# A four-stage transformer layer on one core: first inputs of the expert stage fetched in other rounds, part of the last x tile copied on chip

## The chip, the cores and the metric

The kernel runs on one core of one Trainium2 chip. The metric is the device time of one execution in microseconds (us); the time before is the median of three runs. The core has the engines PE (TensorE, matrix products and transposes), DVE (VectorE), ACT (ScalarE), POOL (GpSimd) and SP (SyncE, which here only issues DMAs), each with its own instruction queue in order. All of them meet at barriers between the four blocks of the program.

## The reference, cut to what matters

Sixteen sequences of 256 tokens with 512 features run through four residual steps:

```
x = x + tanh(g_xattn[0]) * retention(layernorm(x), ctx)        # step 1
x = x + tanh(g_ffn[0])   * bitlinear_ffn(layernorm(x))         # step 2, hidden 2048
x = x + tanh(g_xattn[1]) * long_conv(ctx, ctx, layernorm(x))   # step 3
x = x + tanh(g_ffn[1])   * experts(layernorm(x))               # step 4, 6 routed + 1 shared
```

Step 2 quantizes each row to whole numbers ahead of both of its products, with a gelu between them. Step 3 is a causal convolution along the feature axis, done as products with Toeplitz blocks. What matters for the change is the place between steps 2 and 3, where x (called x2) leaves one stage and enters the next.

## The kernel before, in words

**Four blocks** follow one another: `setup_block`, `scores_block` (scores and gates of all tokens, quantized weights), `attn_block` (steps 1 and 2 from the scores on) and `experts_block` (steps 3 and 4). A block starts on every engine when all engines have finished the block before.

**The attention block** works on eight chunks (0 to 7) of 512 tokens, each of four row tiles (0 to 3) of 128 tokens. A row tile of step 2 goes: first product `mm1` (L925), gelu on ACT (L691), largest value on DVE, rounding on ACT, conversion `ahq` to bf16 on DVE (L829), a DMA transpose `turn_h` issued by SP (L560), the second product `mm2` on PE (L933, 16 matmuls), `residual` on DVE (L835, into the tile `ax2`), and `store` by SP (L582) to the DRAM tensor x2. `mm2` of a row waits for the transpose of that row and for the residual of the row before, because there is one PSUM bank for it. The order on each engine is a list written out by hand, round by round; SP's rounds run from -2 to 9. In SP's round i stand transposes and stores of chunks i-1 and i-2, the transposes `turn_y` (L554) of chunk i and i-1, and loads of the chunks to come: `load_x` (L548), `load_v` (L539) and `load_gate` (L543), 1 MB each.

**Early loads.** Three tiles that the attention block no longer needs at its end (`o`, `stage`, `gate`) take the first inputs of the expert block while attention still runs. In round 7 SP issues `fetch_context` (L564, 1 MB into `stage`), `fetch_constants` (L569 to L572, 704 KB into `gate`) and `fetch_x` (L578, three loads of 256 KB into `o`). `fetch_x` stands at the end of round 7, right ahead of the transposes of rows 2 and 3 of chunk 6 that open round 8. The rows of a tile of x2 for the expert block are cut out of DRAM so:

```
dram["x2"].rearrange("(j b g r) d -> g j b r d", j=TJ, b=4, g=NCH)[q, j]
```

with b = 4 sequences of r = 32 rows each: group 0 takes the first 32 tokens of every sequence. Tile 3 of group 0 needs 32 rows of each of sequences 12 to 15, of which 12 and 13 lie in chunk 6 and 14 and 15 in chunk 7 (rows 0 to 31 of its row tiles 0 and 2).

**End of the attention block.** SP waits at L965 until every store of x2 has landed and the early loads are in. Then comes the barrier.

**Start of the expert block.** `load_first` (L1072 to L1076) loads x tile 3 of group 0 from DRAM (256 KB), the routing weights `wroute` (16 KB) and `skipD` (16 KB). DVE starts with `norm_stats` (L1524, four tiles of x, waits for all of x), then waits for the two constants, writes `gb` (L1667), waits for ACT's two setup copies `e_bd` and `e_wr` (L1396, L1397), makes their low parts (L1669, L1670) and goes on with `add_skip` (L1540). ACT starts with the wait for the two constants, the two setup copies, then `cut_t` (L1341, waits for `add_skip`), `keys` (L1334, L1335), `norm_x` (L1314), `read_x2T` (L1319). PE starts with transposes of x (L1843). There is no work of the expert products (step 4) yet: group 0 first runs its convolution alone (until about 810 us).

Of the kernel before, what the change touches and what calls it, by code (L numbers as in the profile page):

```python
# [18 lines left out]
P = 128  # L19
B, S, D = 16, 256, 512  # L20
KT = D // P
HEADS = 4
CH = 512
NCH = B * S // CH
TJ = CH // P
HID = 2048
HT = HID // P
START = 1
# [103 lines left out]
def scores_block(nc, ctx, dram, keep):  # L132
# [6 lines left out]
    sb = lambda n, s, d=F32: st.enter_context(nc.sbuf_tensor(n, s, d))  # L139
    sem = lambda n: ctx.enter_context(nc.semaphore(n))  # L140
    x = keep["stage"]
# [3 lines left out]
    c_hi, c_lo = sb("c_hi", [P, KT, CH], F32R), sb("c_lo", [P, KT, CH], F32R)  # L145
    q_hi, q_lo = sb("q_hi", [P, HEADS, CH], F32R), sb("q_lo", [P, HEADS, CH], F32R)
    gate, val = keep["gate"], keep["o"]
    raw = [sb("raw_w1", [P, HID]), sb("raw_w2", [P, HID])]
    zeros = sb("zeros", [P, CH], F32R)
    ones = sb("ones_f32", [P, P])  # L150
    stats = sb("stats", [P, TJ, 6])
# [316 lines left out]
def attn_block(nc, ctx, dram, keep):  # L468
# [4 lines left out]
    sb = lambda n, s, d=F32: st.enter_context(nc.sbuf_tensor(n, s, d))  # L473
    sem = lambda n: ctx.enter_context(nc.semaphore("a_" + n))
    START = 2
# [5 lines left out]
    gate, o = keep["gate"], keep["o"]  # L481
    z = sb("az", [P, KT, CH])
    z_hi, z_lo = sb("az_hi", [P, KT, CH], F32R), sb("az_lo", [P, KT, CH], F32R)
    y = sb("ay", [P, TJ, D])
# [2 lines left out]
    h = sb("ah", [P, 2, HID])  # L487
    hq = sb("ahq", [P, 2, HID], BF16)
    hqT = sb("ahqT", [P, 2, HT, P], BF16)
    x2 = sb("ax2", [P, TJ, D])  # L490
    ostats, omv = sb("aostats", [P, 2, 6]), sb("aomv", [P, 2, 2])
    ove, orstd, oshift = (sb(n, [P, 2]) for n in ("aove", "aorstd", "aoshift"))
    stats, mv = sb("astats", [P, TJ, 6]), sb("amv", [P, TJ, 2])
# [12 lines left out]
         "oT_done og_done z_done zhi_done zlo_done wo_done x1_done stats_done mom_done scale_done "  # L506
         "y_done yg_done qs_done round_done yq_done h_done gelu_done "
         "hs_done hround_done hq_done mm2_done x2_done x2_out early_in consts_done dq2w_done shift_done").split())
    yT_in, hT_in = ([sem(f"{n}{b}") for b in range(2)] for n in ("yT_in", "hT_in"))
    x_v = dram["x"].rearrange("(c j p) d -> c p j d", j=TJ, p=P)  # L510
    x2_v = dram["x2"].rearrange("(c j p) d -> c j p d", j=TJ, p=P)
# [13 lines left out]
    def at(op, c, *which):  # L525

        if 0 <= c < NCH:
            op(c, *which)
# [3 lines left out]
    @block.sync  # L532
    def _(sp):
        def load_v(n):
            if n == 0:
                sp.sem_inc(v_in, 16)
            else:
                sp.wait_ge(vlo_done, START + n)
                sp.dma_start(keep["stage"][:], dram["vals"][n]).then_inc(v_in, 16)  # L539

        def load_gate(n):
            sp.wait_ge(z_done, START + 4 * n)
            sp.dma_start(gate[:], dram["gates"][n]).then_inc(gate_in, 16)  # L543

        def load_x(n):
            if n >= 2:
                sp.wait_ge(x2_done, START + 4 * (n - 1))
            sp.dma_start(x1(n), x_v[n]).then_inc(x_in, 16)  # L548

        def turn_y(q, a):  # L550
            sp.wait_ge(yq_done, START + 4 * q + 2 * a + 2)
            if q > 0:
                sp.wait_ge(h_done, 16 * (q - 1) + 4 * (2 * a + 2))
            sp.dma_start_transpose(yqT[:, 2 * a:2 * a + 2].rearrange("p j k n -> p (j k) n"),  # L554
                                   yq[:, 2 * a:2 * a + 2].rearrange("p j d -> p (j d)")).then_inc(yT_in[a], 16)

        def turn_h(c, j):
            sp.wait_ge(hq_done, START + 4 * c + j + 1)
            sp.wait_ge(mm2_done, START + 4 * c + j - 1)
            sp.dma_start_transpose(hqT[:, j % 2], hq[:, j % 2]).then_inc(hT_in[j % 2], 16)  # L560

        def fetch_context():
            sp.wait_ge(vlo_done, START + NCH)
            sp.dma_start(early(keep)[1], dram["ctxG"].rearrange("g (k p) n -> g p k n", p=P)[0]).then_inc(early_in, 16)  # L564

        def fetch_constants():
            rest = early(keep)[2]
            sp.wait_ge(z_done, START + 4 * NCH)
            sp.dma_start(rest[:, 0], dram["toep"][0]).then_inc(early_in, 16)  # L569
            sp.dma_start(rest[0:WROWS, 2], dram["bdown"]).then_inc(early_in, 16)  # L570
            sp.dma_start(rest[:, 1, 0:4 * 64], dram["below"]).then_inc(early_in, 16)
            sp.dma_start(rest[:, 1, 4 * 64:], dram["above"]).then_inc(early_in, 16)  # L572

        def fetch_x():
            sp.wait_ge(oT_done, 4 * NCH)
            sp.wait_ge(x2_out, START + 16 * TJ * (NCH - 2))
            for j in range(TJ - 1):
                sp.dma_start(early(keep)[0][:, j], x2_rows(dram, 0, j)).then_inc(early_in, 16)  # L578

        def store(c, j):  # L580
            sp.wait_ge(x2_done, START + 4 * c + j + 1)
            sp.dma_start(x2_v[c, j], x2[:, j]).then_inc(x2_out, 16)  # L582

        sp.sem_inc(x2_out, START)
        for i in range(-2, NCH + 2):
            at(turn_h, i - 2, 2)
            at(turn_h, i - 2, 3)
            at(store, i - 2, 0)
            at(turn_y, i - 1, 1)
            at(store, i - 2, 1)  # L590
            at(store, i - 2, 2)
            at(load_x, i)
            at(store, i - 2, 3)
            at(turn_h, i - 1, 0)
            at(load_v, i + 2)
            if i == NCH - 1:
                fetch_context()
            at(load_gate, i + 1)
            if i == NCH - 1:
                fetch_constants()  # L600
            at(turn_h, i - 1, 1)
            at(turn_y, i, 0)
            if i == NCH - 1:
                fetch_x()
        sp.wait_ge(x2_out, START + 16 * TJ * NCH)
        sp.wait_ge(early_in, 16 * (5 + TJ - 1))

    @block.gpsimd
    def _(pool):
# [358 lines left out]
def experts_block(nc, ctx, dram, keep):  # L968
# [9 lines left out]
    START = 2  # L978
# [4 lines left out]
    x, c, rest = early(keep)  # L983
# [16 lines left out]
    sg, sgw, hd = sb("sg", [P, CH]), rest[:, 3], rest[:, 2]  # L1000
    lgT = sgw[0:16]
    hd_hi, hd_lo = sb("hd_hi", [P, 2, CH], F32R), sb("hd_lo", [P, 2, CH], F32R)
    y = sb("y", [P, KT, CH])
    bd_raw, bd = hd[0:WROWS], sb("bd", [WROWS, D], F32R)
    wr_raw, wr = xnat[:, 0:KT, 0:8], sb("wr", [P, KT, 16], F32R)

# [47 lines left out]
    def _(sp):  # L1054
# [13 lines left out]

        def load_first():

            sp.sem_inc(x_in, 16 * (TJ - 1))
            sp.dma_start(x[:, TJ - 1], x2_rows(dram, 0, TJ - 1)).then_inc(x_in, 16)  # L1072
            sp.sem_inc(c_in, 16)
            sp.sem_inc(t_in, 16)
            sp.dma_start(wr_raw, dram["wroute"]).then_inc(const_in, 16)
            sp.dma_start(skip[:], dram["skipD"]).then_inc(const_in, 16)  # L1076

        def load_x(q):
            if q == 0:
                load_first()  # L1080
                return
            sp.wait_ge(xq_done, START + 4 * q)
            sp.wait_ge(x2T_done, START + 2 * q)
            for j in range(TJ):
                sp.dma_start(x[:, j], x2_rows(dram, q, j)).then_inc(x_in, 16)

# [182 lines left out]
    def _(act):  # L1269
# [114 lines left out]
        def copy_x3(g, k):  # L1384

            act.wait_ge(x3_done, START + g + 1)
            act.wait_ge(y_out, START + 16 * g)
            if g == 0:
                act.wait_ge(gb_done, 1)
            nc.scalar.activation(y[:, k], x3T[:, k], ACT.Identity, bias=gb[:, k:k + 1]).then_inc(y_copied, 1)  # L1390

        for s in (silu_done, xq_done, x2T_done, ke_done, qe_done, xnat_done, y_copied):
# [612 lines left out]
def early(keep):  # L2005

    return keep["o"][:], keep["stage"][:], keep["gate"][:]


def x2_rows(dram, q, j):  # L2010

    return dram["x2"].rearrange("(j b g r) d -> g j b r d", j=TJ, b=4, g=NCH)[q, j]
# [9 lines left out]
def build(nc, dram):  # L2022
    with ExitStack() as ctx:
        sb = lambda n, s, d=F32: ctx.enter_context(nc.sbuf_tensor(n, s, d))
        keep = {"vecs": sb("vecs", [P, V_COLS]), "gains": sb("gains", [P, 4]), "ident": sb("ident", [P, P]),
                "identb": sb("identb", [P, P], BF16), "wmean": sb("wmean", [P, 2])}
        keep.update({"stage": sb("stage", [P, TJ, D]), "o": sb("o", [P, TJ, D]), "gate": sb("gate_held", [P, KT, CH])})
        attn = ctx.enter_context(ExitStack())
        at = lambda n, s, d=F32: attn.enter_context(nc.sbuf_tensor(n, s, d))
        keep.update({"at_hi": at("at_hi", [P, HEADS, CH], F32R), "at_lo": at("at_lo", [P, HEADS, CH], F32R),  # L2030
                     "wo_hi": at("wo_hi", [P, KT, D], F32R), "wo_lo": at("wo_lo", [P, KT, D], F32R),
                     "w1q": at("w1q", [P, KT, HID], BF16), "w2q": at("w2q", [P, HT, D], BF16), "gam": at("gam", [P, D])})
        sc = ctx.enter_context(ExitStack())
        at = lambda n, s, d=F32: sc.enter_context(nc.sbuf_tensor(n, s, d))
        keep.update({"wg_hi": at("wg_hi", [P, KT, D], F32R), "wg_lo": at("wg_lo", [P, KT, D], F32R),
                     "wh_hi": at("wh_hi", [P, HEADS, P], F32R), "wh_lo": at("wh_lo", [P, HEADS, P], F32R),
                     "g_hi": at("g_hi", [P, HEADS, P], F32R), "g_lo": at("g_lo", [P, HEADS, P], F32R),
                     "mask": at("mask", [P, HEADS, CH])})
        setup_block(nc, ctx, dram, keep)
        scores_block(nc, ctx, dram, keep)  # L2040
        sc.close()
        attn_block(nc, ctx, dram, keep)
        attn.close()
        experts_block(nc, ctx, dram, keep)
# [61 lines left out]
```

## Time and profile before

| | us |
|---|---|
| median of three runs | 2111.09 (2109.89 to 2111.77) |
| profiled execution, its own time | 2112.08 |
| its span, first to last instruction | 2110.3 |
| outside of the span | 1.78 |
| attention block ends, first DMA of the expert block | 689.35 |

Times in the profile count from the span's start. PE is busy for 93% of the span; the granted clock of PE is 0.967 of full in the mean, with the low stretches at the ramp between the attention and the expert block. A row of the timeline has start, duration, engine, line, operation, output<-inputs by tile name, how many instructions were merged, and in brackets how long the engine was idle before it and what ended that. SPq rows are SP issuing a DMA: the duration is how long SP was busy issuing, not the transfer.

### The profile page before, as it was taken

The page shows a single profiled execution, that of the slowest core. Times are in us where ns is not written, and L with a number is a line of the kernel's source. Part 1 is how long each engine was busy: PE and PEld are TensorE (multiplying, and loading weights), DVE is VectorE, ACT ScalarE, POOL GpSimd, SP SyncE. Part 2 cuts the span into 40 slices and gives each one's busy share as a digit, 9 for nine tenths or more (in the row PEclk, how much of TensorE's full clock was granted, in tenths as well). Part 3 has the DMA queues.
Part 4 walks back from the last instruction along what each step waited for, and adds up shares of the span by engine and source line. Part 5 has one row for each costly group of instructions (what it writes and reads, how often), then busy time and mean ns, then how long its engine had stood idle before and what let it go on. Part 6 is the DMA issues. An engine that isn't in the chain of part 4 may idle for free.

```text
span 2110.3 us, 28277 instructions
## 1 busy us (share of the span) xinstructions
PE 1955.2 (93%) x10162; PEld 1580.1 (75%) x10162; DVE 1493.0 (71%) x2223; ACT 1005.8 (48%) x1403; POOL 992.6 (47%) x759
## 2 busy tenths in 40 slices
PE   4999768999997467999999999999999999999998
PEld 3989755666653356888888888888888888888886
DVE  4776648888884595876876786786787687687422
ACT  3336427777674316426335435534633633743532
POOL 1110035444430224656666566566565666565464
PEclk9999979999999677999999999999999999999999
DMA  5666324556566022243242341432423424322421
GB/s 205 234 234 236 143 100 112 138 145 163 152 134 120 21 66 96 75 115 96 98 123 92 109 121 64 146 91 86 144 70 106 146 70 115 126 75 73 132 95 65
DMA packets 170031, 249.61 MB, mean 118 GB/s; under 512 B 91280, under 2 KB 92688, under 8 KB 163632
## 3 DMA queue, kind: packets, MB, share of 16 engines
q1 hardware_dynamic: 169616, 247.86, 38.2%
q8 instruction: 75, 1.23, 0.2%
q14 instruction: 52, 0.43, 0.1%
q10 hardware_dynamic: 288, 0.10, 0.0%
HBM read 193.26 MB, written 33.69 MB: 108 GB/s over the span
## 4 chain that ended last, share of the span: by engine, by line
PE 59%; DVE 4%; DMA 2%; issue 1%; SPq 1%; ACT 0%; POOL 0%; DVEq 0%; ACTq 0%
PE e_ps_u L54 5%; PE e_ps_u L56 5%; PE e_ps_u L55 5%; PE e_ps_out L54 5%; PE e_ps_out L55 5%; PE e_ps_out L56 5%; PE e_ps_g L54 4%; PE e_ps_g L56 4%; PE e_ps_g L55 4%; PE e_ps_m L54 3%; PE e_ps_m L55 3%; PE e_ps_m L56 3%; DMA e_dn_raw<-in_md 1%; DVE e_x3T L1581 1%; PE e_ps_m L1855 1%
## 5 line engine op out<-in xcount | busy, mean ns | idle before, releaser
L1165 POOL TENSOR_TENSOR e_gu_lo<-e_gu_raw,e_gu_hi 128x1024 fp32r<-128x1024 f32 (+1 forms) x128 | 285.3, 2231 | 176.7 <-ACT e_gu_hi L1278 176.7
L1581 DVE TENSOR_REDUCE e_x3T<-e_zp 128x128 f32<-128x1024 f32 x128 | 266.3, 2081 | 7.1 <-ACT e_y L1390 5.8
L1170 POOL TENSOR_TENSOR e_dn_lo<-e_dn_raw,e_dn_hi 128x512 fp32r<-128x512 f32 x128 | 180.3, 1411 | 118.5 <-ACT e_dn_hi L1284 117.6
L1186 POOL TENSOR_TENSOR e_kv_raw<-e_ke 128x512 f32<-128x512 f32 x128 | 146.2, 1142 | 131.8 <-DVE e_kv_lo L1549 122.3
L54 PE MATMUL e_ps_u<-e_xn_hi,e_gu_hi 128*128 128x512 f32 x512 | 205.9, 402 | 0.0
L54 PE MATMUL e_ps_out<-e_hd_hi,e_dn_hi 128*128 128x512 f32 x512 | 203.9, 398 | 0.0
L56 PE MATMUL e_ps_u<-e_xn_hi,e_gu_lo 128*128 128x512 f32 x512 | 202.3, 395 | 0.0
L55 PE MATMUL e_ps_u<-e_xn_lo,e_gu_hi 128*128 128x512 f32 x512 | 202.2, 395 | 0.0
L56 PE MATMUL e_ps_out<-e_hd_hi,e_dn_lo 128*128 128x512 f32 x512 | 202.0, 395 | 0.0
L55 PE MATMUL e_ps_out<-e_hd_lo,e_dn_hi 128*128 128x512 f32 x512 | 202.0, 394 | 0.0
L54 PE MATMUL e_ps_m<-e_kv_hi,e_t_hi 128*128 128x288 f32 x592 | 177.5, 300 | 17.5 <-DVE e_kv_lo L1549 10.7
L1519 DVE TENSOR_TENSOR e_hd_lo<-gate_held,e_hd_hi 128x512 fp32r<-128x512 f32 x128 | 145.0, 1133 | 68.3 <-ACT e_hd_hi L1308 68.1
L1177 POOL TENSOR_TENSOR gate_held<-e_sg,e_wb 128x512 f32<-128x512 f32 x96 | 138.3, 1441 | 115.3 <-ACT e_sg L1292 65.1
L1347 ACT ACTIVATE e_kv_hi<-e_kv_raw 128x576 fp32r<-128x576 f32 x128 | 85.9, 678 | 195.7 <-PE e_ps_m L56 92.5
L55 PE MATMUL e_ps_m<-e_kv_lo,e_t_hi 128*128 128x288 f32 x592 | 176.8, 299 | 0.0
L56 PE MATMUL e_ps_m<-e_kv_hi,e_t_lo 128*128 128x288 f32 x592 | 176.7, 299 | 0.0
L1565 DVE TENSOR_TENSOR e_zp<-e_ps_m,e_qe 128x512 f32<-128x512 f32 x120 | 82.7, 689 | 131.9 <-PE e_ps_m L56 131.7
L1284 ACT ACTIVATE e_dn_hi<-e_dn_raw 128x512 fp32r<-128x512 f32 x128 | 79.3, 626 | 179.4 <-PE e_ps_out L56 153.1
L1278 ACT ACTIVATE e_gu_hi<-e_gu_raw 128x1024 fp32r<-128x1024 f32 (+1 forms) x128 | 120.8, 944 | 78.1 <-issue 44.1
L54 PE MATMUL e_ps_g<-e_xn_hi,e_gu_hi 128*128 128x512 f32 x384 | 151.5, 394 | 0.0
L56 PE MATMUL e_ps_g<-e_xn_hi,e_gu_lo 128*128 128x512 f32 x384 | 151.4, 394 | 0.0
L55 PE MATMUL e_ps_g<-e_xn_lo,e_gu_hi 128*128 128x512 f32 x384 | 151.3, 394 | 0.0
(247 smaller groups left out, 5045.8 us busy)
## 6 DMA issues: line engine op xcount, KB each, us to landing
e_gu_raw<-in_mgu SPq DMA_DIRECT2D x96, 512.0 KB, 3.8
e_dn_raw<-in_md SPq DMA_DIRECT2D x128, 256.0 KB, 3.0
e_wb<-wts SPq DMA_DIRECT2D x8, 1536.0 KB, 7.4
stage<-in_x SPq DMA_DIRECT2D x8, 1024.0 KB, 6.8
c<-in_ctxT SPq DMA_DIRECT2D x8, 1024.0 KB, 5.8
raw_w<-in_w1T SPq DMA_DIRECT2D x8, 1024.0 KB, 4.8
raw_w<-in_w2T SPq DMA_DIRECT2D x8, 1024.0 KB, 7.4
gates<-gate_held SPq DMA_DIRECT2D x8, 1024.0 KB, 4.8
```

The lines of the kernel that those rows point to most:

```text
L54: nc.tensor.matmul(out, w_hi, x_hi, start=first, stop=False, skip_group_check=skip)
L55: nc.tensor.matmul(out, w_hi, x_lo, start=False, stop=False, skip_group_check=skip)
L56: return nc.tensor.matmul(out, w_lo, x_hi, start=False, stop=last, skip_group_check=skip)
L1165: nc.gpsimd.tensor_tensor(gu_lo[:, s % 2, a], gu_raw[:, s % 2, a], f32(gu_hi[:, s % 2, a]), ALU.subtract).then_inc(gulo_done, 1)
L1170: nc.gpsimd.tensor_tensor(dn_lo[:, s % 2], dn_raw[:, s % 2], f32(dn_hi[:, s % 2]), ALU.subtract).then_inc(dnlo_done, 1)
L1177: nc.gpsimd.tensor_tensor(sgw[:], sg[:], wb[:, (s - SHARED) // 2], ALU.mult).then_inc(sgw_done, 1)
L1186: nc.gpsimd.tensor_tensor(out[:, :, 0:32].rearrange("p b (d i) -> p b d i", i=CD), view(ke, m * B * EXT, (EXT, B), (0, 4), (1, CD)), view( ...
L1278: nc.scalar.activation(gu_hi[:, s % 2, a], gu_raw[:, s % 2, a], ACT.Copy).then_inc(guhi_done, 1)
L1347: nc.scalar.activation(kv_hi[:, u % KT], kv_raw[:, u % 2], ACT.Copy).then_inc(kvhi_done, 1)
L1519: nc.vector.tensor_tensor(hd_lo[:, s % 2], hd[:], f32(hd_hi[:, s % 2]), ALU.subtract).then_inc(hdlo_done, 1)
L1565: nc.vector.tensor_tensor(zv(68, (21, 4), (1, 8)), yv(0, (8, 4), (1, 8)), qv(0, (1, 4), (1, 8)), ALU.mult).then_inc(prod_done, 1)
L1581: nc.vector.tensor_reduce(x3T[:, lb].rearrange("p (b n) -> p b n", b=B)[:, :, hh * CD:(hh + 1) * CD], zv(5, (1, 8), (21, 8)), AX.X, ALU.ad ...
```

## The change

- The x2 tile of the attention block (`ax2`) becomes a tile `x2_held` that lives for the whole program. The second raw weight tile of the scores block and the output tile `y` of the expert block use the same memory.
- `fetch_context` moves from SP's round 7 to round 6.
- `fetch_x` moves from the end of round 7 to the end of round 8, and now also loads 32 rows each of sequences 12 and 13 into tile 3, as two DMAs, behind a wait for the stores of chunk 6.
- In round 9 two DMAs copy rows 0 to 31 of row tiles 0 and 2 of chunk 7 from `x2_held` into tile 3, on chip. The first stands behind the last two transposes and ahead of the first store, the second behind the second store.
- The attention block's end no longer waits for the stores of x2, only for the early loads. The waits for the stores go to `load_x` of the later groups and to ACT's first write of `y`.
- `load_first` no longer loads x tile 3.

```
@@ attn_block, sync engine @@
         def fetch_x():
             sp.wait_ge(oT_done, 4 * NCH)
             sp.wait_ge(x2_out, START + 16 * TJ * (NCH - 2))
             for j in range(TJ - 1):
                 sp.dma_start(early(keep)[0][:, j], x2_rows(dram, 0, j)).then_inc(early_in, 16)
+            sp.wait_ge(x2_out, START + 16 * TJ * (NCH - 1))
+            for b in range(2):
+                sp.dma_start(early(keep)[0][32 * b:32 * b + 32, TJ - 1], x2_rows(dram, 0, TJ - 1)[b]).then_inc(early_in, 16)
+
+        def copy_x(j):
+
+            b = 2 + j // 2
+            sp.wait_ge(x2_done, START + 4 * (NCH - 1) + j + 1)
+            sp.dma_start(early(keep)[0][32 * b:32 * b + 32, TJ - 1], x2[0:32, j]).then_inc(early_in, 16)
...
         for i in range(-2, NCH + 2):
             at(turn_h, i - 2, 2)
             at(turn_h, i - 2, 3)
+            if i == NCH + 1:
+                copy_x(0)
             at(store, i - 2, 0)
             at(turn_y, i - 1, 1)
             at(store, i - 2, 1)
+            if i == NCH + 1:
+                copy_x(2)
             at(store, i - 2, 2)
             at(load_x, i)
             at(store, i - 2, 3)
             at(turn_h, i - 1, 0)
             at(load_v, i + 2)
-            if i == NCH - 1:
+            if i == NCH - 2:
                 fetch_context()
             at(load_gate, i + 1)
             if i == NCH - 1:
                 fetch_constants()
             at(turn_h, i - 1, 1)
             at(turn_y, i, 0)
-            if i == NCH - 1:
+            if i == NCH:
                 fetch_x()
-        sp.wait_ge(x2_out, START + 16 * TJ * NCH)
-        sp.wait_ge(early_in, 16 * (5 + TJ - 1))
+        sp.wait_ge(early_in, 16 * (5 + TJ - 1 + 4))
@@ experts_block @@
-    y = sb("y", [P, KT, CH])
+    y = keep["x2"]
...
         def load_first():
-            sp.sem_inc(x_in, 16 * (TJ - 1))
-            sp.dma_start(x[:, TJ - 1], x2_rows(dram, 0, TJ - 1)).then_inc(x_in, 16)
+            sp.sem_inc(x_in, 16 * TJ)
...
             sp.wait_ge(xq_done, START + 4 * q)
             sp.wait_ge(x2T_done, START + 2 * q)
+            sp.wait_ge(keep["x2_out"], START + 16 * TJ * NCH)
...
             if g == 0:
                 act.wait_ge(gb_done, 1)
+                act.wait_ge(keep["x2_out"], START + 16 * TJ * NCH)
```

## Rows read from the trace of the kernel before

**Rows 1.** The page: its head line.

```profile
span 2110.3 us, 28277 instructions
```

**Rows 2.** The chain that ended last, 685 to 830 us: start, us, what.

```profile
689.35 5.49 DMA o<-x
694.86 2.48 DVE e_stats L1524 x4
698.11 0.72 DVE e_bd L1669
...
715.21 0.58 PE e_ps_m L54
```

**Rows 3.** Timeline of PE, the last second products of the attention block.

```profile
635.65 3.63 PE L925 MATMUL ps_h<-w1q,ayqT 128*128 128x512 bf16 x16
647.62 5.06 PE L933 MATMUL ps_y<-w2q,ahqT 128*128 128x512 bf16 x16 [8.34 <-DMA ahqT<-ahq]
...
672.30 3.61 PE L933 MATMUL ps_y<-w2q,ahqT 128*128 128x512 bf16 x16 [1.87 <-DMA ahqT<-ahq]
676.76 3.63 PE L933 MATMUL ps_y<-w2q,ahqT 128*128 128x512 bf16 x16 [0.85 <-DVE ax L835]
682.29 3.61 PE L933 MATMUL ps_y<-w2q,ahqT 128*128 128x512 bf16 x16 [1.90 <-DMA ahqT<-ahq]
```

**Rows 4.** Timeline of SP's DMA issues, 589 to 680 us.

```profile
590.46 2.78 SPq L560 DMA_TRANSPOSE ahqT<-ahq  x1
...
611.50 0.38 SPq L548 DMA_DIRECT2D ax<-in_x  x1
...
612.54 5.33 SPq L560 DMA_TRANSPOSE ahqT<-ahq  x1
...
633.88 1.83 SPq L578 DMA_DIRECT2D o<-x  x3
635.82 9.64 SPq L560 DMA_TRANSPOSE ahqT<-ahq  x1
...
635.82 11.58 SPq L560 DMA_TRANSPOSE ahqT<-ahq  x2
...
667.80 1.69 SPq L560 DMA_TRANSPOSE ahqT<-ahq  x1
```

**Rows 5.** Busy time by stretch; the last three columns: PEclk, DMA share, GB/s.

```profile
644.00:645.00 1.00, 0.00 (x0) 0.00 (x0) 0.00 (x0) 0.00 (x0) 0.00 (x0) 0.50 0.27 97
```

**Rows 6.** DMA issues: KB each, median us from issue to landing; then transposes alone.

```profile
x<-ax SPq DMA_DIRECT2D x32, 256.0 KB, 2.7
...
e_xnat<-in_wroute SPq DMA_DIRECT2D x1, 16.0 KB, 3.0
e_skip<-in_skipD SPq DMA_DIRECT2D x1, 16.0 KB, 4.4
...
DMA to landing us min/median/max: 4.2/4.4/11.7
```

**Rows 7.** Timeline of all engines across the end of the attention block.

```profile
679.82 7.22 SPq L582 DMA_DIRECT2D x<-ax  x4
...
685.94 0.75 DVE L835 SCALAR_TENSOR_TENSOR ax<-ps_y,adq,ax 128x512 f32<-128x512 f32 x1 [4.76 <-PE ps_y L933]
...
690.77 0.60 SPq L1076 DMA_DIRECT2D e_skip<-in_skipD  x1
...
695.21 0.63 ACT L1396 ACTIVATE e_bd<-gate_held 96x512 fp32r<-96x512 f32 x1 [19.04 <-DMA e_skip<-in_skipD]
695.75 0.21 ACT L1397 ACTIVATE e_wr<-e_xnat 128x32 fp32r<-128x32 f32 x1
...
698.98 0.35 DVE L1540 SCALAR_TENSOR_TENSOR gate_held<-ident,e_skip,gate_held 128x128 f32<-128x128 f32 x1
699.36 0.63 ACT L1341 ACTIVATE e_t_hi<-gate_held 128x512 fp32r<-128x512 f32 x1 [3.40 <-DVE gate_held L1540]
```

**Rows 8.** Waits of SP's queue: us in total, times, longest.

```profile
SPq L965 <- DMA x<-ax: 1.6, 1, 1.6
```

More of the change, by code:

```diff
@@ L147, in scores_block @@
     gate, val = keep["gate"], keep["o"]
-    raw = [sb("raw_w1", [P, HID]), sb("raw_w2", [P, HID])]
+    raw = [sb("raw_w1", [P, HID]), keep["x2"][:].rearrange("p j d -> p (j d)")]
     zeros = sb("zeros", [P, CH], F32R)
@@ L489, in attn_block @@
     hqT = sb("ahqT", [P, 2, HT, P], BF16)
-    x2 = sb("ax2", [P, TJ, D])
+    x2 = keep["x2"]
     ostats, omv = sb("aostats", [P, 2, 6]), sb("aomv", [P, 2, 2])
@@ L508, in attn_block @@
          "hs_done hround_done hq_done mm2_done x2_done x2_out early_in consts_done dq2w_done shift_done").split())
+    keep["x2_out"] = x2_out
     yT_in, hT_in = ([sem(f"{n}{b}") for b in range(2)] for n in ("yT_in", "hT_in"))
@@ L578, in fetch_x, with copy_x @@
                 sp.dma_start(early(keep)[0][:, j], x2_rows(dram, 0, j)).then_inc(early_in, 16)
+            sp.wait_ge(x2_out, START + 16 * TJ * (NCH - 1))
+            for b in range(2):
+                sp.dma_start(early(keep)[0][32 * b:32 * b + 32, TJ - 1], x2_rows(dram, 0, TJ - 1)[b]).then_inc(early_in, 16)
+        def copy_x(j):
+            b = 2 + j // 2
+            sp.wait_ge(x2_done, START + 4 * (NCH - 1) + j + 1)
+            sp.dma_start(early(keep)[0][32 * b:32 * b + 32, TJ - 1], x2[0:32, j]).then_inc(early_in, 16)
         def store(c, j):
@@ L587, in _ @@
             at(turn_h, i - 2, 3)
+            if i == NCH + 1:
+                copy_x(0)
             at(store, i - 2, 0)
@@ L590, in _ @@
             at(store, i - 2, 1)
+            if i == NCH + 1:
+                copy_x(2)
             at(store, i - 2, 2)
@@ L595, in _ @@
             at(load_v, i + 2)
-            if i == NCH - 1:
+            if i == NCH - 2:
                 fetch_context()
@@ L602, in _ @@
             at(turn_y, i, 0)
-            if i == NCH - 1:
+            if i == NCH:
                 fetch_x()
-        sp.wait_ge(x2_out, START + 16 * TJ * NCH)
-        sp.wait_ge(early_in, 16 * (5 + TJ - 1))
+        sp.wait_ge(early_in, 16 * (5 + TJ - 1 + 4))
     @block.gpsimd
@@ L1002, in experts_block @@
     hd_hi, hd_lo = sb("hd_hi", [P, 2, CH], F32R), sb("hd_lo", [P, 2, CH], F32R)
-    y = sb("y", [P, KT, CH])
+    y = keep["x2"]
     bd_raw, bd = hd[0:WROWS], sb("bd", [WROWS, D], F32R)
@@ L1069, in load_first @@
         def load_first():
-            sp.sem_inc(x_in, 16 * (TJ - 1))
-            sp.dma_start(x[:, TJ - 1], x2_rows(dram, 0, TJ - 1)).then_inc(x_in, 16)
+            sp.sem_inc(x_in, 16 * TJ)
             sp.sem_inc(c_in, 16)
@@ L1083, in load_x @@
             sp.wait_ge(x2T_done, START + 2 * q)
+            sp.wait_ge(keep["x2_out"], START + 16 * TJ * NCH)
             for j in range(TJ):
@@ L1389, in copy_x3 @@
                 act.wait_ge(gb_done, 1)
+                act.wait_ge(keep["x2_out"], START + 16 * TJ * NCH)
             nc.scalar.activation(y[:, k], x3T[:, k], ACT.Identity, bias=gb[:, k:k + 1]).then_inc(y_copied, 1)
@@ L2026, in build @@
                 "identb": sb("identb", [P, P], BF16), "wmean": sb("wmean", [P, 2])}
-        keep.update({"stage": sb("stage", [P, TJ, D]), "o": sb("o", [P, TJ, D]), "gate": sb("gate_held", [P, KT, CH])})
+        keep.update({"stage": sb("stage", [P, TJ, D]), "o": sb("o", [P, TJ, D]), "gate": sb("gate_held", [P, KT, CH]),
+                     "x2": sb("x2_held", [P, TJ, D])})
         attn = ctx.enter_context(ExitStack())
```

## The prediction

> **What bounds the kernel now.** I read the head of the page first: the span is 2110.3 us [rows 1]. The profiled execution took 2112.08 us, that is 1.78 outside of the span and 0.99 above the median of 2111.09. I make the sum against the profiled execution and take the same number of microseconds off the median. A measurement of this kernel can tell about 0.2% from no change, 4.2 us.
>
> Second, the chain of waits across the two blocks. It runs from the load of x tile 3 at the expert block's start (5.49 us) through DVE's statistics to the first convolution product at 715.21 [rows 2], each step on a semaphore of the one before. From there DVE, PE, ACT and POOL hand work to each other with no load that ends late, so I take everything behind the start of the expert block as rigid: what comes off ahead of it comes off the end.
>
> Third, PE at the attention block's end. There are two kinds of gap before the second products: one of 8.34 us at 647.62, the only large one, in which PE waited for a transpose, and small ones of 1.87, 0.85 and 1.90 us before the last three products [rows 3]. Fourth, SP's queue, to see why that transpose was late. A transpose takes SP 1.69 or 2.78 us to issue where no load stands just ahead, 5.33 behind a 1 MB load, and 9.64 behind the three x loads of `fetch_x` [rows 4]. Fifth, the stretches: in the middle of the gap the DMA engines are busy for 0.27 at 97 GB/s, and the granted clock of PE is down to 0.50 [rows 5], the lower of its two levels (1.2 GHz). A share of 0.27 is four of sixteen engines, at some 24 GB/s each. So the x loads run on four engines only, and the transpose behind them on the queue comes late.
>
> The Trainium skill has the reason ("DMA: Bandwidth & Descriptors", section "Why a DMA increments its semaphore by 16 and not by 1"): a DMA uses the largest number of engines up to 16 that divides the slowest dimension of both access patterns. The x rows are cut as 4 x 32 x 512, so four by that rule; the trace agrees with its share of 0.27.
>
> **The change part by part.**
>
> *A, the stall in round 8.* With `fetch_x` gone from the end of round 7, the transpose of row 2 of chunk 6 can be issued where the first load stood, at 633.88, and lands 4.4 later [rows 4, 6], at 638.3. PE is busy with first products until 639.28 [rows 3], so the gap goes: 8.34 us. The product behind it took 5.06 us where the others took 3.63, for the low clock: another 1.43. Sum 9.8. What is late next is nothing of the DMA: row 3's transpose follows with over 2 us to spare. Bounds: 0, if the gap has another cause, to 9.8.
>
> *B, the stall it makes in round 9.* `fetch_x` now follows the transpose of row 1 of chunk 7, whose issue ends at 669.49 [rows 4], and precedes the one of row 2. (Times of this paragraph are on the clock of before; A shifts them all.) In the trace the second product could start 13.74 us after the first x load was issued (633.88 to 647.62 [rows 3, 4]). The same distance from 669.55 gives 683.3. It started at 676.76, so 6.5 later. PE would have been idle for over 7 us since the product of 672.30, so it runs at the low clock again: +1.43. The last product then waits only for the residual (0.85) and no more for its own transpose (1.90): -1.0. SP is held for 9.64 us in the row 2 transpose and some 1.9 in row 3's (11.58 for both [rows 4]), which still lands ahead of need. B costs 6.9. Bounds: 0, if the transpose is not held, to 8.3, if the last product is at the low clock as well. The two loads of 32 rows (64 KB each) have no row. They lie on the same queue ahead of the same transpose. Lower bound nothing but SP's issue, hidden under the drain; upper bound 64 KB on one engine each, which at 24 GB/s is 2.7 us, 5.4 for both if they share it. I take nothing: nearest are the 128-row stores, whose 256 KB land in 2.7 us in all [rows 6].
>
> By the skill's rule above, 32 rows as the slowest dimension go to sixteen engines, which makes these loads cheap; by four engines, as the x rows show, both together would add some 1.3 us.
>
> *Context load, a round earlier.* It stands where `load_v` of a later chunk stood in the rounds before, with the same 1 MB ahead of the same transpose, and the second products of those rounds show no gap: nothing. If that cover is gone it costs what a transpose behind 1 MB costs, 5.33 instead of 1.7 to 2.8 [rows 4], some 3 us.
>
> *Copies on chip in round 9.* The first goes behind the transposes, its source being done long before; each copy costs SP a fraction of a microsecond, beside the last product. The second is queued behind the residual of row 2 with the stores of rows 2 and 3 behind it. It has some 4.5 us, the time of one product and one residual, to land before SP passes the last store. No copy within the chip is in the trace; the bounds are a store (2.7) and the x load (5.49) [rows 2, 6]; I take the store's, so it is hidden; at the other end it costs 1 us.
>
> *C, the wait for the last store.* SP waited 1.6 us at the block's end for it [rows 8]; now it does not. Gain 1.6. The store still lands ahead of the later loads that wait for it.
>
> *D, the constants.* The x load goes from the head of the block's queue, and `skipD` is then the second issue instead of the third: half of 1.42 us (689.35 to 690.77 [rows 2, 7]), 0.7. It landed at 695.21 [rows 7], right after the x load (694.84), 4.4 after its issue; the other load of its size lands in 3.0 [rows 6]. Without the x load on the queue I take 3.2. So constants are in 3.9 us after the start, not 5.86: gain 1.95 (0.7 to 2.15).
>
> *E, the statistics.* DVE could begin its low parts only at 698.11, when the statistics that began at 694.86 were done, 3.25 us [rows 2]; ACT had the setup copies ready at 695.96 [rows 7]. With x complete at the start, the statistics run while the constants are on their way, 3.25 within 3.9 us. The low parts then follow the setup copies: gain 2.05 (0, if something else holds DVE). Then come `add_skip`, `e_t_hi` and the chain as before.
>
> *Memory.* The shared tiles and the later waits for stores cost nothing: their conditions are met some hundred microseconds before.
>
> Sum: -9.8 + 6.9 - 1.6 - 1.95 - 2.05 = -8.5 us. On the profiled execution 2103.6, on the median **2102.6**.
>
> **The rivals.**
>
> 1. *Nothing is held in round 9*, since the x loads drain faster or the transpose slips past them. B is 0: 15.4 us faster, 2095.7. Against it: the identical sequence of loads and transpose held it for 9.64 us.
> 2. *The pieces are not cheap*: the two small loads go to one engine and add 5.4 us ahead of the transpose, gain 3.1, 2108.0, within 0.2%. For it: every 64 KB of x per engine took that time; against: stores of 128 rows, cut row by row, land 256 KB in 2.7 us [rows 6]. A rule of the skill speaks for it ("DMA: Bandwidth & Descriptors", section "Rules for kernel authors"): many small transfers should be joined to one large, below 64 KB it is mostly overhead. No run here shows that yet.
> 3. *The ramp does not give*: something else than x and constants holds the first instructions of the expert block, D and E are 0. Gain 4.5, 2106.6.
> 4. *Slower: the gap of round 8 is not the loads'*, but belongs to the transposes at that place. Then A is 0, while the loads add their stall at the end: -5.6 + 6.9, 2112.4. If they hold both last transposes (the second 9.64 too instead of 1.9), row 3's lands 10.5 late, B is 11.9 with the clock and the time 2117.4. It decides above B = 9.8. Against it: four busy engines during the whole gap [rows 5] and quick transposes wherever no load is ahead [rows 4].
>
> **How the numbers follow.** Forecast 60%, rival 1 10%, rival 2 12%, rival 3 10%, rival 4 8%. The range goes from 2097.5 (B at 1.8, between forecast and rival 1) to 2108.0 (rival 2) and leaves out rivals 1 and 4. The forecast alone has 2100 to 2105, from the bounds of B and D. Faster by over 0.2%: forecast, rival 1 and two thirds of rival 3, 0.76. Within 0.2%: rival 2, the rest of rival 3 and a part of rival 4, 0.17. Slower: 0.07.
>
> **What the changed profile would show.** A: the transpose of row 2 of chunk 6 takes SP some 2 us, and PE has no gap there. B: the transpose of row 2 of chunk 7 takes 8 to 10 us, with a gap of some 7 us before its second product. C: the expert block's first DMA follows the last store's issue by less than 1 us. D and E: the setup copy `e_bd` starts 3.9 us after that DMA, `e_t_hi` some 2.1 us after it, and from `e_t_hi` to the end the span is as before, 1410.9 us. The prediction is wrong if B is as large as A, or if `e_bd` still waits 5.8 us.

## The result and the profile after

The changed kernel takes 2101.0 us (median of five, 2100.36 to 2102.72); the kernel before took 2111.09 in the same comparison. The ratio is 0.9951, with a 95% interval of 0.9939 to 0.9962: faster by 8.0 to 12.9 us. The forecast was 2102.6, a gain of 8.5.

The profiled execution, whose own time is 2101.0, has this head line on its page:

```profile
span 2099.2 us, 28253 instructions
```

PE at the end of the attention block, as in [rows 3] (start, duration, engine, line, operation; in brackets the idle time ahead and what ended it):

```profile
629.96 3.63 PE L946 MATMUL ps_y<-w2q,ahqT 128*128 128x512 bf16 x16
633.92 3.63 PE L938 MATMUL ps_h<-w1q,ayqT 128*128 128x512 bf16 x15 [0.33 <-DMA ayqT<-ayq]
637.38 3.62 PE L946 MATMUL ps_y<-w2q,ahqT 128*128 128x512 bf16 x16
...
660.52 3.61 PE L946 MATMUL ps_y<-w2q,ahqT 128*128 128x512 bf16 x16 [1.76 <-DMA ahqT<-ahq]
672.65 5.03 PE L946 MATMUL ps_y<-w2q,ahqT 128*128 128x512 bf16 x16 [8.52 <-DMA ahqT<-ahq]
678.53 3.63 PE L946 MATMUL ps_y<-w2q,ahqT 128*128 128x512 bf16 x16 [0.85 <-DVE x_held L848]
```

The gap of 8.34 us before row 2 of chunk 6 is gone, and one of 8.52 stands before row 2 of chunk 7. The slow product at the low clock (5.03) has moved with it. SP's queue, as in [rows 4], and then the transposes of the last three chunks in short (min/median/max in ns):

```profile
620.68 1.74 SPq L561 DMA_TRANSPOSE ahqT<-ahq  x1
...
631.93 6.76 SPq L561 DMA_TRANSPOSE ahqT<-ahq  x2
...
657.94 2.22 SPq L579 DMA_DIRECT2D o<-x  x3
660.20 1.50 SPq L582 DMA_DIRECT2D o<-x  x2
661.80 10.85 SPq L561 DMA_TRANSPOSE ahqT<-ahq  x2
```

```profile
L561 SPq DMA_TRANSPOSE ahqT<-ahq x12: 1724/2102/8722, 565.4 to 670.6; - x12
```

One transpose of twelve is held for 8.72 us; it is the one behind the x loads, now in the pair that starts at 661.80. The stretches in its gap, as in [rows 5] (last columns: PEclk, DMA share, GB/s):

```profile
666.00:667.00 1.00, 0.00 (x0) 0.00 (x0) 0.05 (x1) 0.00 (x0) 0.00 (x0) 1.00 0.26 100
...
668.00:669.00 1.00, 0.00 (x0) 0.00 (x0) 0.00 (x0) 0.00 (x0) 0.00 (x0) 0.86 0.26 98
669.00:670.00 1.00, 0.00 (x0) 0.00 (x0) 0.00 (x0) 0.00 (x0) 0.00 (x0) 0.50 0.27 93
```

Again four engines of sixteen (0.26) at 100 GB/s. The share stays so until 670 us, and the issue of the held transpose ends at 670.52: SP was busy with it until the loads ahead were through. The time that the queue needs for what stands on it is called its drain below. The way into the expert block, as in [rows 7]:

```profile
684.09 0.66 SPq L1087 DMA_DIRECT2D e_xnat<-in_wroute  x1
...
684.80 0.62 SPq L1088 DMA_DIRECT2D e_skip<-in_skipD  x1
684.83 2.47 DVE L1538 BATCH_NORM_STATS2 e_stats<-o 128x6 f32<-128x512 f32 x4 [1.88 <-SPq L1084]
...
686.91 0.63 ACT L1410 ACTIVATE e_bd<-gate_held 96x512 fp32r<-96x512 f32 x1 [22.43 <-DMA e_skip<-in_skipD]
...
688.08 0.73 DVE L1683 TENSOR_TENSOR e_bd<-gate_held,e_bd 8x512 fp32r<-8x512 f32 x1
...
689.33 0.63 ACT L1354 ACTIVATE e_t_hi<-gate_held 128x512 fp32r<-128x512 f32 x1 [1.67 <-DVE gate_held L1554]
```

Between these marks the two traces differ as follows; each line is the length after less the length before.

| from | to | us before | us after | difference |
|---|---|---|---|---|
| start of the span | first products ahead of row 2, chunk 6 | 635.65 | 633.92 | -1.7 |
| those | second product of row 1, chunk 7 (A) | 36.65 | 26.60 | -10.0 |
| that | last second product (B) | 9.99 | 18.01 | +8.0 |
| that | first DMA of the expert block (C) | 7.06 | 5.56 | -1.5 |
| that | `e_bd` (D) | 5.86 | 2.82 | -3.0 |
| `e_bd` | `e_t_hi` (E) | 4.15 | 2.42 | -1.7 |
| `e_t_hi` | end of the span | 1410.94 | 1409.87 | -1.1 |
| sum | | 2110.3 | 2099.2 | -11.1 |

Five lines hold the steps of the prediction, -8.3 together. The first holds the move of the context load and the shared tile, the last the moved waits for the stores; the prediction put all three at nothing.

### The profile page after: what moved, and what is told of

It reads as the page before. It is cut to its first block, busy times and chain, and to the rows that moved or that the text cites. A ratio compares the mean times of both kernels' runs of the same rounds, so it can differ in the third digit from the quotient of the medians.

```text
span 2099.2 us, 28253 instructions
## 1 busy us (share of the span) xinstructions
PE 1951.3 (93%) x10132; PEld 1578.5 (75%) x10162; DVE 1495.3 (71%) x2223; ACT 1005.0 (48%) x1403; POOL 991.5 (47%) x759
## 4 chain that ended last, share of the span: by engine, by line
PE 61%; DVE 4%; DMA 1%; issue 1%; ACT 1%; SPq 0%; POOL 0%; DVEq 0%; ACTq 0%
PE e_ps_u L54 6%; PE e_ps_u L55 6%; PE e_ps_u L56 6%; PE e_ps_out L54 5%; PE e_ps_out L56 5%; PE e_ps_out L55 5%; PE e_ps_g L54 4%; PE e_ps_g L56 4%; PE e_ps_g L55 4%; PE e_ps_m L54 4%; PE e_ps_m L55 4%; PE e_ps_m L56 3%; DVE e_x3T L1595 1%; PE e_ps_m L1869 1%; DMA e_dn_raw<-in_md 1%; PE e_ps_m L1900 1%
```

## The experiments

**The three x loads back at the end of round 7.** `fetch_x` is parted: the three loads keep the name, the wait for chunk 6 and the two loads of 32 rows (the pieces) become `fetch_pieces`, which stays in round 8.

```
         at(turn_y, i, 0)
+        if i == NCH - 1:
+            fetch_x()
         if i == NCH:
-            fetch_x()
+            fetch_pieces()
```

> The changed kernel with its three loads of x tiles 0 to 2 put back at the end of SP's round 7; the two loads of 32 rows stay in round 8. Theory (the three loads hold whatever transpose stands behind them; 9.8 us in round 8, 8.0 in round 9; the small loads are cheap): the gap of some 8.3 us before the second product of row 2 of chunk 6 is back, the 8.5 us gap before row 2 of chunk 7 is gone, and the time is 2101.0 + 9.8 - 8.0 = 2102.8. Rival (the small loads go to one engine each and are a good part of the stall in round 9): the transpose of row 2 of chunk 7 still takes 4 to 7 us to issue, and the time is 2105 to 2108.

Measured: 2105.59 us, ratio 0.9977 to the kernel before (0.9968 to 0.9986), so 3.0 to 6.8 us faster than that. PE and SP:

```profile
645.74 4.95 PE L950 MATMUL ps_y<-w2q,ahqT 128*128 128x512 bf16 x16 [8.29 <-DMA ahqT<-ahq]
...
670.24 3.61 PE L950 MATMUL ps_y<-w2q,ahqT 128*128 128x512 bf16 x16 [1.79 <-DMA ahqT<-ahq]
674.70 3.63 PE L950 MATMUL ps_y<-w2q,ahqT 128*128 128x512 bf16 x16 [0.85 <-DVE x_held L852]
680.24 3.61 PE L950 MATMUL ps_y<-w2q,ahqT 128*128 128x512 bf16 x16 [1.91 <-DMA ahqT<-ahq]
```

```profile
667.55 1.67 SPq L584 DMA_DIRECT2D o<-x  x2
669.32 1.88 SPq L561 DMA_TRANSPOSE ahqT<-ahq  x1
```

The gap went back with the loads. The two small loads are just ahead of the row 2 transpose (667.55), which takes 1.88 us as where nothing is ahead, and PE has no more idle time there than before: the pieces are cheap, and rival 2 of the prediction is refuted. The time lies in the range that this rival gave, and I had given the theory 2102.8; that number had been worked out from the median of 2101.0, which may hold a part of the first and the last line of the table, where no step stands. Taken from the kernel before, the steps C, D and E alone give a gain of 6.2 us, inside of the interval.

**The three x loads in the middle of round 7**, ahead of the constants, the pieces again in round 8.

```
         if i == NCH - 1:
+            fetch_x()
             fetch_constants()
         at(turn_h, i - 1, 1)
         at(turn_y, i, 0)
         if i == NCH:
-            fetch_x()
+            fetch_pieces()
```

> The changed kernel with the three loads ahead of the constants in round 7, between the transposes of rows 0 and 1 of chunk 6, where PE has over 9 us of other work between the two second products; the small loads stay in round 8. Theory (the stall is the four engines' drain of some 7.7 us, and costs only where the transpose behind it has no slack): no gap over 2 us before any second product of the last two chunks, 2101.0 - 8.0 = 2093.0, at most 2095 if row 1 of chunk 6 is late by some 2 us. Rival (the drain is paid wherever the loads stand, as 704 KB of constants follow and the queue holds both): a gap of 5 us or more before row 1 of chunk 6, and 2098 to 2101.

Measured: 2099.05 us, ratio 0.9946 (0.9933 to 0.9960). The time is in the rival's range, and the gap just under the rival's 5 us; the theory's 2093 was missed. PE, SP, then a stretch behind the constants:

```profile
634.96 5.30 PE L949 MATMUL ps_y<-w2q,ahqT 128*128 128x512 bf16 x16 [4.50 <-DMA ahqT<-ahq]
```

```profile
618.55 1.82 SPq L579 DMA_DIRECT2D o<-x  x3
...
623.09 9.73 SPq L561 DMA_TRANSPOSE ahqT<-ahq  x1
```

```profile
627.00:629.00 2.00, 2.00 (x11) 0.88 (x9) 1.68 (x7) 0.53 (x1) 0.14 (x1) 1.00 0.26 99
```

The 8 us stall at the end went, and a gap of 4.50 us with a slow product (5.30) came before row 1 of chunk 6. I had misjudged the slack of that transpose: in the changed kernel it is issued at 620.68 and its product starts at 629.96, which leaves 9.3 less 4.4 us of transfer, some 4.9, and not over 9. Here the transpose was issued 2.4 us later, most of it a wait of SP for a store (1.6 us) ahead of the loads, and its issue took 8.0 us longer (9.73 against 1.74). That is 10.4 us against a slack of 4.9, and this trace runs some 0.5 us behind the other one there, so about 5 are left; the gap is 4.50. The stall costs 6 us here, 4.50 of gap and 1.7 of slow product. The rival's reason, the constants, does not fit the stretch: at 627 us only a share of 0.26 is left, that of the x loads.

**The three loads apart**, each ahead of a transpose with some slack of its own, the pieces where they were. The wait for the stores changes too: each load waits only for the stores of the two chunks that its tile is read from, and no more for those of chunk 5.

```
-            sp.wait_ge(x2_out, START + 16 * TJ * (NCH - 2))
+            sp.wait_ge(x2_out, START + 16 * TJ * (2 * j + 2))
...
         if i == NCH - 1:
+            fetch_x(0)
             fetch_constants()
...
         at(store, i - 2, 0)
+        if i == NCH:
+            fetch_x(1)
         at(turn_y, i - 1, 1)
+        if i == NCH:
+            fetch_x(2)
         at(store, i - 2, 1)
```

> The changed kernel with the three x loads apart: one ahead of the constants in round 7, one behind the first store of chunk 6 in round 8, one behind the next transpose of y. Each is followed by 2.6 us of drain on four engines where the next transpose has about as much to spare. Theory (a stall is the drain less the slack of the transpose behind it): no gap of PE over 2.5 us before any second product of the last two chunks, and the 8.0 us of the stall are saved: 2093 to 2095, some 8 us below the changed kernel of the same job. Rival (every load on the queue costs its drain, as the version with the three loads in the middle of round 7 gave 5.6 us back): gaps of some 2 us at three places, 2097 to 2100.

Measured: 2094.84 us, ratio 0.9917 (0.9904 to 0.9931). By their ratios to the kernel before, this version is 0.34% below the changed kernel, some 7 us, and the two intervals do not meet. It is the fastest of all versions. PE:

```profile
648.66 6.22 PE L944 MATMUL ps_h<-w1q,ayqT 128*128 128x512 bf16 x28 [0.37 <-DMA ayqT<-ayq]
655.38 3.61 PE L952 MATMUL ps_y<-w2q,ahqT 128*128 128x512 bf16 x16 [0.50 <-DMA ahqT<-ahq]
...
661.50 3.61 PE L952 MATMUL ps_y<-w2q,ahqT 128*128 128x512 bf16 x16 [1.64 <-DMA ahqT<-ahq]
665.96 3.63 PE L952 MATMUL ps_y<-w2q,ahqT 128*128 128x512 bf16 x16 [0.85 <-DVE x_held L854]
671.47 3.61 PE L952 MATMUL ps_y<-w2q,ahqT 128*128 128x512 bf16 x16 [1.88 <-DMA ahqT<-ahq]
```

The same three loads of the same bytes now cost some 0.9 us of PE's time (0.37 and 0.50), as the theory has it: a stall is the drain less the slack of the transpose behind it. The loads no longer wait for the stores of chunk 5 here. In the version before, that wait was 1.6 of the 4.50 us of gap, by subtraction, and without it the product behind might not have been slow; no run parts the loads and keeps the wait, so how much of the gain over that version is the parting's own is not shown. The gaps that remain before the last three products are those of [rows 3].

**Each x load cut into four of 32 rows**, in the place of the changed kernel.

```
             for j in range(TJ - 1):
-                sp.dma_start(early(keep)[0][:, j], x2_rows(dram, 0, j)).then_inc(early_in, 16)
+                for b in range(4):
+                    sp.dma_start(early(keep)[0][32 * b:32 * b + 32, j], x2_rows(dram, 0, j)[b]).then_inc(early_in, 16)
```

> The changed kernel with each of the three x loads of round 8 cut into four loads of 32 rows (twelve DMAs, same place, same bytes). Theory (the 128-row loads run on four engines because their rows are cut as 4 x 32, and the drain of these four holds the transpose): the DMA share behind the loads is well above 0.27, the transpose of row 2 of chunk 7 takes SP 2 to 4 us instead of 8.7; but twelve issues of some 0.7 us keep SP busy for 8.5 us, so the gap of PE stays at 5 to 8 us and the time is 2099 to 2101. Rival (the queue is held by the bytes or by the HBM side, not by the number of engines): the transpose still takes 8 to 9 us behind the issues, the gap is 13 us or more and the time 2106 or above.

Measured: 2101.24 us, ratio 0.9943 (0.9929 to 0.9956). SP, then PE, then a stretch in the loads:

```profile
658.19 6.29 SPq L580 DMA_DIRECT2D o<-x  x12
...
665.51 1.92 SPq L561 DMA_TRANSPOSE ahqT<-ahq  x1
```

```profile
670.02 6.55 PE L947 MATMUL ps_y<-w2q,ahqT 128*128 128x512 bf16 x16 [5.59 <-DMA ahqT<-ahq]
```

```profile
663.00:665.00 2.00, 1.43 (x7) 0.46 (x5) 0.53 (x1) 1.77 (x1) 0.00 (x0) 1.00 0.48 140
```

With the same bytes in the same place the transpose takes 1.92 us instead of 8.72. Not all of the difference is the engines': SP was busy with the twelve issues for 6.29 us, and the bytes drained meanwhile. Counted from the start of the first load to the end of the transpose's issue it is 9.24 us (658.19 to 667.43) where the changed kernel took 12.58 (657.94 to 670.52). These 3.3 us are what the cut gives: the loads moved at 140 GB/s with a share of 0.48, where four engines moved 100. So the number of engines sets the drain, and not the bytes alone. The time stays, just above the theory's range: the gap is 2.9 us shorter, but the granted clock had fallen just ahead of the product (0.59 in the stretch from 669 to 670), which took 1.5 us longer (6.55).

**The context load back in round 7.**

```
-            if i == NCH - 2:
+            if i == NCH - 1:
                 fetch_context()
```

> The changed kernel with the 1 MB context load back in SP's round 7, ahead of the constants. Theory (its move costs and gives nothing, since row 1 of chunk 6 has over 4 us to spare): the transpose of row 1 of chunk 6 takes some 4 us instead of 1.7, no new gap of PE, 2101 within 1 us. Rival (1.7 MB ahead of that transpose make it late): a gap of 1 to 3 us before row 1 of chunk 6, 2102 to 2104.

Measured: 2101.64 us, ratio 0.9950 (0.9936 to 0.9963). SP and PE:

```profile
621.92 4.07 SPq L561 DMA_TRANSPOSE ahqT<-ahq  x1
```

```profile
631.21 3.63 PE L946 MATMUL ps_y<-w2q,ahqT 128*128 128x512 bf16 x16
```

The transpose of row 1 of chunk 6 takes 4.07 us instead of 1.74, and PE goes into its product (631.21) without a gap. Moving the context gives nothing by itself.

**The wait for the last store back at the block's end.**

```
+        sp.wait_ge(x2_out, START + 16 * TJ * NCH)
         sp.wait_ge(early_in, 16 * (5 + TJ - 1 + 4))
```

> The changed kernel with the wait for the last store back at the end of the attention block, nothing else. Theory: the first DMA of the expert block starts 7.0 us after the start of the last second product, as in the kernel before, instead of 5.6; 1.5 us slower, 2102.5. Rival (the wait was hidden behind the barrier or the last copy): no change, 2101.

Measured: 2104.94 us, ratio 0.9966 (0.9952 to 0.9979). PE and SP:

```profile
635.43 3.63 PE L939 MATMUL ps_h<-w1q,ayqT 128*128 128x512 bf16 x15 [0.35 <-DMA ayqT<-ayq]
...
680.13 3.63 PE L947 MATMUL ps_y<-w2q,ahqT 128*128 128x512 bf16 x16 [0.85 <-DVE x_held L849]
```

```profile
687.32 0.66 SPq L1088 DMA_DIRECT2D e_xnat<-in_wroute  x1
```

The first DMA of the expert block comes 7.19 us after the last product's start, 1.6 more than in the changed kernel. By their ratios the two versions differ by more, some 3 us, but the intervals meet: 1.6 is the trace's reading, and the time alone doesn't fix it. The spans of the two traces differ by 4.9 us, of which 3.2 lie in the stretches of the first and the last line of the table.

**x tile 3 loaded from DRAM again**, without the pieces and the copies, with the wait of the last experiment.

```
-            sp.sem_inc(x_in, 16 * TJ)
+            sp.sem_inc(x_in, 16 * (TJ - 1))
+            sp.dma_start(x[:, TJ - 1], x2_rows(dram, 0, TJ - 1)).then_inc(x_in, 16)
```

> The changed kernel without the four small DMAs into x tile 3: the expert block loads it from DRAM at its start as before, and the attention block waits for its last store as before. Theory (1.5 us for the store's wait, 4.8 for the load and for DVE's statistics at the start of the expert block): 2101.0 + 6.3 = 2107.3, and the first setup copy of ACT starts some 5.9 us after the first DMA of the expert block. Rival (the start of the expert block is held by something else, and the gain there came with the traces): 2102.5 to 2104.

Measured: 2108.98 us, ratio 0.9983 (0.9974 to 0.9992). Timeline at the start of the expert block:

```profile
686.95 0.55 SPq L1079 DMA_DIRECT2D o<-x  x1
...
692.89 0.63 ACT L1405 ACTIVATE e_bd<-gate_held 96x512 fp32r<-96x512 f32 x1 [26.95 <-DMA e_skip<-in_skipD]
...
697.04 0.63 ACT L1349 ACTIVATE e_t_hi<-gate_held 128x512 fp32r<-128x512 f32 x1 [3.41 <-DVE gate_held L1549]
```

From the first DMA to `e_bd` it is 5.94 us, to `e_t_hi` 10.09; in the changed kernel 2.82 and 5.24. The load of tile 3 and what is behind it are worth 4.85 us. What is left of the gain here, 1.7 to 5.5 us by the interval, holds A less B, 2.0 by the table.

**The shared tile alone**, on the kernel before.

```
-    raw = [sb("raw_w1", [P, HID]), sb("raw_w2", [P, HID])]
+    raw = [sb("raw_w1", [P, HID]), keep["x2"][:].rearrange("p j d -> p (j d)")]
...
-    x2 = sb("ax2", [P, TJ, D])
+    x2 = keep["x2"]
...
-    y = sb("y", [P, KT, CH])
+    y = keep["x2"]
```

> The kernel before with the shared tile alone: the x2 tile lives for the whole program and the second raw weight tile and the output tile use its memory; no DMA is moved. The parts read from the traces make 8.1 us of the 10.1 measured; some 2 us lie ahead of the end of the attention block and some 1 us behind the ramp. Theory (memory costs nothing, the rest is spread between executions): 2111.1, within 1 us. Rival (the shared tiles change conflicts or addresses and give the rest): 2108 to 2109.

Measured: 2110.46 us, ratio 1.0002 (0.9993 to 1.0011). No effect that can be seen: the interval goes from 1.5 us faster to 2.3 slower and leaves out the rival's range. The mark of the table's first line is reached here at

```profile
633.23 3.63 PE L925 MATMUL ps_h<-w1q,ayqT 128*128 128x512 bf16 x15
```

and in the kernel before, with the same DMAs and products up to there, at 635.65. The version with the store's wait reaches it at 635.43, 1.5 us after the changed kernel, with the same instructions up to there: that line moves by itself from one execution to the next.

## Why the prediction was right, and where its sizes were off

- *A*, 9.8 predicted, which was also its upper bound, 10.0 read in the trace; the 0.2 are no more than that stretch varies (36.65 us before, 36.42 with the loads put back). The stall was the loads', as the first two experiments show: it followed the three loads to either place. Rival 4, which gave it to the place, is out.
- *B*, 6.9 predicted, 8.0 read. The mechanism was right; the size was taken by the distance from first load to product in the old place (13.74 us), and it was 14.71 in the new one (657.94 to 672.65). In the version without the pieces (x tile 3 from DRAM) the same distance is 14.35 (659.35 to 673.70), so of the 0.97 more the pieces account for 0.4 at most; the rest belongs to the new place, and what in it costs more is not shown. Rival 1, nothing held, is out.
- *Pieces and context*, nothing predicted; nothing seen of the context, and of the pieces at most the 0.4 us of B. The bound of one engine for each piece was far off: the transpose behind them took 1.88 us. The rule of the Trainium skill on the number of engines ("DMA: Bandwidth & Descriptors", section "Why a DMA increments its semaphore by 16 and not by 1") has four for the x rows and sixteen for 32 rows. The traces agree as far as they go, with a share of 0.26 for the one and of 0.48 for the other: more than four, but no run shows all sixteen at work on it, as the issues come one by one.
- *Copies on chip*: hidden, as predicted. SP went from the last store (issued by 683.30) on to the next block (684.09) without a wait for them.
- *C*, 1.6 predicted, 1.5 read, 1.6 with the wait put back.
- *D*, 1.95 predicted with a bound of 2.15, 3.0 read: the step that missed its bound. The constants landed 2.1 us after the second issue (684.80 to 686.91). I had taken the landing time of the other small load (3.0) as the least, although it had stood behind the x load itself.
- *E*, 2.05 predicted, 1.7 read. With the constants in earlier, DVE's statistics (684.83 to 688.08) are again what the low parts wait for, so a part of D could not be had. Of D and E together 4.0 were predicted and 4.8 read; rival 3, in which neither came, is out.
- *The whole*: the steps sum to 8.3 in the trace where the prediction had 8.5. That they agree so well is in part luck: B cost 1.1 us more than predicted and D gave 1.1 more. The measured 10.1 has an interval of 8.0 to 12.9, so the rest need not be explained; the lines outside of the steps (-1.7 and -1.1) are of the size by which traces with the same instructions there differ, from 633.2 to 635.7 us for the first line and from 1409.9 to 1412.8 for the last. So what lies behind the start of the expert block was as rigid as the prediction took it to be, within that spread.

## What to carry to other kernels

A wait that is removed comes back where the moved work is put: before moving a load, read how long the queue needs to drain it and how long the next transfer on the same queue, one that an engine waits for, can be late. Here three loads cost 8 us in one place, 6 in another, and under 1 us when each stood ahead of a transfer with slack of its own. A low DMA share during a stall (0.26) says that few engines carry the transfer, and then its bytes alone do not set its time: cut into twelve loads, the same bytes moved at 140 GB/s instead of 100, though the twelve issues took SP 6.29 us.

## What was not expected of the hardware

Two constants of 16 KB landed 2.1 us after the second one's issue once no larger load was ahead of them, against 4.4 before. PE's granted clock fell to 0.50 between 668 and 669 us in the changed kernel, after PE had been idle since 664.1, and the product after that took 5.03 us. With a gap of only 5.59 us (the x loads cut into twelve) the clock was lost as well, just ahead of the product; it stayed at 0.50 from 670 to 676, and the product took 6.55. With a gap of 4.50 (the loads in the middle of round 7) it fell when the product had already begun (0.70 in the stretch from 635 to 636, then 0.50), and that product took 5.30. A shorter gap did not mean a faster product.
